# Opening an attention block without barriers: batch 0 first, all weights fetched at once, the filling spread over eight banks

## The chip, the cores and the metric

One core of a Trainium2 chip runs the whole program. Its engines are TensorE (PE: matmuls, with weight loads PEld beside them), VectorE (DVE), ScalarE (ACT), GpSimd (POOL) and SyncE (SP, which issues DMAs). Each runs its own instructions in order and waits on semaphores. The metric is the device time of one execution in microseconds (us); lower is better.

## The reference

One transformer block with adaptive layer norm, on x of 4 batches, 1024 tokens, width 128:

```
mod = (silu(c) @ wmod) -> sa, ca, ga, sb, cb, gb     # six rows of 128 per batch
ga = sign(ga) * max(|ga|, 0.25);  gb likewise
h = layernorm(x) * (1 + ca) + sa
x = x + ga * attention(h)        # 16 heads of 64, causal softmax, q, k, v, o weights 128 x 1024
h = layernorm(x) * (1 + cb) + sb
x = x + gb * experts(h)          # 32 experts, 4 per token, and a shared one
```

## The kernel before, in words

The program is a row of blocks; at the end of each, every engine waits for all the others. The ones that matter here:

- `setup` (lines 129 to 200): SP fetches c and the four batches of x, ACT fetches wmod. DVE forms silu(c) and spreads it over 128 columns (L175), PE makes all six rows of mod for the four batches in 16 matmuls over eight PSUM banks (L197, L198), DVE copies them out (L177, L178), adds 1 to CA and CB and clamps the gates GA and GB (L185 to L190).
- `layernorm_stats` (L203): mean and rstd of all 32 tiles of 128 tokens. DVE takes the sums (L220) and the squares of the first 16 tiles, ACT those of the other 16 (L239), then the square root (L242).
- `attention_weights` (L876): fetches the four weights of 128 x 1024 into the ring `probs_t`. Q, K and V are each split in a high part of 32-bit reduced precision and a low part (ACT L936 and L938, DVE L916 to L922); the output weights are turned by PE (L928) and copied by ACT (L940). POOL writes constants.
- the block of `attention`: SP writes 24 stretches of zeros to DRAM, DVE normalises batch 0 in four operations over its 8 tiles (`h_step`, L719), PE turns h (L484), and then a list of passes runs on every engine (`sequences`).

A pass handles one pair of heads of one batch: 8 pairs by 4 batches, so 32 of them and tails. It has 12 steps. In step i PE does the transposed scores of unit i (`scores_t`, L414, into `ps_st`, two buffers of two banks), ACT their exponential into the ring (L663), POOL the causal mask (L361), DVE the running sum of weights (L822), PE the product with V two steps later (L459, into `ps_o`). In the same steps the next pair is prepared: projections of Q and K in four parts (L377 to L379, into `ps_p`; ACT takes the high part, `high_part` L628 and L631, DVE the low part, `low_part` L741 and L743), and 12 plain scores for the row maxima (`scores`, L430, into `ps_mx`; DVE reduces them, `maxima` L752). DVE then splits the maxima (`split_max`, L765 to L771) and PE turns them (`turn_max`, L442), so that ACT has the shift for the scores (L645). Every second pass also makes V for the next two pairs (`project_v`, through `ps_p`). PSUM's eight banks are `ps_st` (four), `ps_mx` (two), `ps_o`, `ps_p`.

Ahead of pass 0, `one_pass(0, -1, False, True, False, False)` runs the steps with the preparing half alone: the filling. Every projection in it goes through the one bank `ps_p`, every maximum through `ps_mx`. The order in each step is written out by hand; an engine that waits holds up all that is behind it.

## Time and profile before

| | |
|---|---|
| median of 3 runs | 1743.69 us (1742.3 to 1743.79) |
| profiled execution | 1749.7 us, span of its instructions 1747.9 us |
| busy over the span | PE 1475.9 us (84%), DVE 1221.3 (70%), ACT 647.8 (37%), POOL 361.8 (21%) |
| mean granted TensorE clock | 0.920 |

How to read it: the span is cut into stretches by the windows view, which gives each engine's busy time, the granted clock of TensorE (1.00 is 2.4 GHz, 0.50 is 1.2 GHz) and what the DMA engines did. The timeline lists instructions by their start, with their duration and, in brackets, how long the engine sat idle before and what ended that.

### The profile page before, as it was taken

To read this page: it belongs to the slowest core of one execution; us is meant where nothing else is said; L and a number is where in the kernel's file an instruction comes from. 1 tells how busy PE (TensorE), PEld (TensorE's weight loads), DVE (VectorE), ACT (ScalarE), POOL (GpSimd) and SP (SyncE) were. 2 spreads that over 40 slices of the span, in tenths; PEclk is the share of its full clock that TensorE was granted. 3 is DMA by queue.
4 is the path that set the end of the run, shared out by engine and by line. 5 is a ranking of instruction groups with operands and counts; after the bars stand their busy time and mean duration, and the time that the engine had idled before them with its cause. 6 is when DMAs were issued, how large, how long until landed. Compare 5 with 4: busy or idle time off the path is not lost. (4 is left out here: it accounts for less than half of the span.)

```text
span 1747.9 us, 27507 instructions
## 1 busy us (share of the span) xinstructions
PE 1475.9 (84%) x9262; PEld 852.7 (49%) x9263; DVE 1221.3 (70%) x2241; ACT 647.8 (37%) x1058; POOL 361.8 (21%) x537
## 2 busy tenths in 40 slices
PE   1599999999999999999999999999651798989700
PEld 0355455454555545555455554554241687767500
DVE  5566877868777787776877767777568566666752
ACT  2244444444444444444444444444351231111100
POOL 1010000100011000110001100011000677637375
PEclk7599999999999999999999999999775899999855
DMA  2700000000000000000000000000050115546422
GB/s 79 315 1 2 2 2 2 2 1 2 2 1 2 1 2 2 2 2 2 2 2 2 2 2 2 1 2 2 1 146 0 61 52 173 175 135 173 131 75 59
DMA packets 111641, 70.74 MB, mean 40 GB/s; under 512 B 32512, under 2 KB 103712, under 8 KB 111520
## 3 DMA queue, kind: packets, MB, share of 16 engines
q1 hardware_dynamic: 103040, 51.43, 10.1%
q0 software_dynamic: 8192, 16.79, 3.4%
q8 instruction: 75, 1.23, 0.3%
q10 hardware_dynamic: 288, 0.92, 0.2%
q14 instruction: 46, 0.38, 0.1%
HBM read 32.67 MB, written 35.65 MB: 39 GB/s over the span
## 5 line engine op out<-in xcount | busy, mean ns | idle before, releaser
L752 DVE TENSOR_REDUCE part_max<-ps_mx 128x2 f32<-128x1024 f32 (+3 forms) x384 | 367.2, 956 | 223.9 <-PE ps_mx L434 141.9
L663 ACT ACTIVATE probs_t<-ps_st 128x1024 f32<-128x1024 f32 (+3 forms) x384 | 311.9, 812 | 402.8 <-PE ps_st L414 344.1
L361 POOL TENSOR_SCALAR_AFFINE_SELECT probs_t<-probs_t 128x256 f32<-128x256 f32 x256 | 109.7, 428 | 1087.8 <-ACT probs_t L663 1087.8
L459 PE MATMUL ps_o<-probs_t,v_two 128*64 128x512 f32 (+3 forms) x1536 | 330.4, 509 | 0.0
L822 DVE TENSOR_TENSOR sums<-sums,probs_t 128x1024 f32<-128x1024 f32 (+3 forms) x256 | 217.7, 850 | 16.9 <-POOL probs_t L361 16.6
L414 PE MATMUL ps_st<-q_hi,k_hi 64*128 64x512 f32 (+2 forms) x768 | 173.8, 449 | 0.0
L414 PEld LDWEIGHTS ps_st<-q_hi,k_hi 64*128 64x128 f32 x768 | 71.5, 183 | 190.6 <-issue 151.7
L430 PE MATMUL ps_mx<-k_hi,q_hi 64*128 64x512 f32 (+2 forms) x768 | 141.5, 363 | 23.3 <-DVE q_lo L743 16.3
L1319 POOL DMA_INDIRECT sorted_h<-h,slot x128 | 123.2, 962 | 126.8 <-POOLq L991 88.1
L459 PEld LDWEIGHTS ps_o<-probs_t,v_two 128*64 128x64 f32 x1536 | 78.9, 135 | 142.9 <-issue 103.8
L1329 POOL DMA_INDIRECT fetched<-sorted_y,slot x128 | 122.8, 959 | 90.2 <-issue 38.4
L414 PE MATMUL ps_st<-q_hi,k_lo 64*128 64x512 f32 (+2 forms) x768 | 133.8, 344 | 0.0
L414 PE MATMUL ps_st<-shift,ones_r 64*128 64x512 f32 (+2 forms) x768 | 133.8, 344 | 0.0
L414 PE MATMUL ps_st<-q_lo,k_hi 64*128 64x512 f32 (+2 forms) x768 | 133.7, 344 | 0.0
L1399 PE MATMUL ps_b<-gate_up,x_t 128*128 x384 | 117.2, 406 | 12.3 <-issue 8.9
L1470 ACT ACTIVATE silu_b<-ps_b 128x256 f32<-128x256 f32 x96 | 36.9, 384 | 168.6 <-PE ps_b L1399 167.1
L430 PEld LDWEIGHTS ps_mx<-k_hi,q_hi 64*128 64x128 f32 x768 | 74.3, 187 | 45.3 <-issue 21.0
L1399 PEld LDWEIGHTS ps_b<-gate_up,x_t 128*128 128x128 f32 x384 | 58.7, 192 | 42.9 <-issue 41.9
L1529 DVE COPY hid_t<-ps_d 128x256 f32<-128x256 f32 x96 | 40.7, 424 | 55.5 <-PE ps_d L1410 53.1
L479 PE MATMUL ps_p<-ot,wot 128*128 128x512 f32 x128 | 73.9, 660 | 3.9 <-DVE ot L790 3.3
L414 PEld LDWEIGHTS ps_st<-shift,ones_r 64*128 64x128 f32 x768 | 72.7, 185 | 8.7
L414 PEld LDWEIGHTS ps_st<-q_hi,k_lo 64*128 64x128 f32 x768 | 72.4, 185 | 8.4
(222 smaller groups left out, 2351.0 us busy)
## 6 DMA issues: line engine op xcount, KB each, us to landing
sorted_h<-zeros SPq DMA_DIRECT2D x24, 512.0 KB, 5.8
rows<-sorted_h SPq DMA_DIRECT2D x48, 256.0 KB, 3.6
sorted_y<-y_rows SPq DMA_DIRECT2D x48, 256.0 KB, 2.3
xs<-in_L_attn_x_BSE SPq DMA_DIRECT2D x4, 512.0 KB, 7.1
inv_row<-inv_parts SPq DMA_DIRECT2D x128, 4.0 KB
raw<-in_L_ffn_gate_w SPq DMA_DIRECT2D x8, 256.0 KB, 3.2
raw<-in_L_ffn_up_w SPq DMA_DIRECT2D x8, 256.0 KB, 3.8
raw<-in_L_ffn_down_w SPq DMA_DIRECT2D x8, 256.0 KB, 4.2
```

What stands on the lines that cost most here:

```text
L361: nc.gpsimd.affine_select(out=d, in_=d, compare_op=ALU.is_ge, fill=0.0, base=0, pattern=[[0, 2], [1, P]], channel_multiplier=-1).then_inc( ...
L414: last = mm(ps_st[:, u % 2, hd, off:BANK], keys[rows], queries[rows], start=n == 0, stop=n == len(terms) - 1)
L430: last = mm(ps_mx[:, hd, 0:width], queries[rows], keys[rows], start=k == 0, stop=k == len(terms) - 1)
L459: last = mm(ps_o[cols, off:BANK], v_two[:, p // 2 % 2, kb, p % 2, cols], probs_t[:, u % RING, hd, off:BANK], start=(kb == 0), stop=(kb == ...
L479: mm(ps_p[:], wot[:, p, :], ot[:, ch, :], start=True, stop=True).then_inc(op_full, 1)
L663: nc.scalar.activation(probs_t[:, u % RING, :, off:BANK], ps_st[:, u % 2, :, off:BANK], ACT.Exp).then_inc(exp_done, 1)
L752: nc.vector.tensor_reduce(part_max[:, :, m], ps_mx[:, :, 0:n], AX.X, ALU.max, negate=True).then_inc(max_done, 1)
L822: nc.vector.tensor_tensor(total[:, :, off:BANK], before[:, :, off:BANK], slot[:, :, off:BANK], ALU.add).then_inc(added, 1)
L1319: nc.gpsimd.indirect_dma_start(sorted_h[g], bass.IndirectOffsetOnAxis(ap=slot[:, t, j:j + 1], axis=0), h[:, t, :], None).then_inc(scattere ...
L1329: nc.gpsimd.indirect_dma_start(fetched[:, t, j, :], None, sorted_y[g], bass.IndirectOffsetOnAxis(ap=slot[:, g * PT + t, j:j + 1], axis=0)) ...
L1399: last = mm(ps_b[:, k % 2, r * 2 * H:(r + 1) * 2 * H], x_t[:, k % 2, r, :], gate_up[:, expert(both, r), :].rearrange("p a c -> p (a c)"), ...
L1529: nc.vector.tensor_copy(hid_t[:, k % 2], halves(ps_d, k, P)).then_inc(hidt_done, 1)
```

## The change

`setup` and `attention_weights` are gone, and `layernorm_stats` is no longer called ahead of attention. Their work, and that of the filling pass, moves into the attention block, as an `opening` on each of PE, ACT and DVE, with no barrier between.

- SP issues c, batch 0 of x, the four weights and then batches 1 to 3, and after POOL's constants the zeros.
- Only batch 0's statistics are taken in the opening, half on DVE and half on ACT; h is made in two halves. Means of batches 1 to 3 are taken by DVE in steps 0 to 2 of pass 0, their squares by ACT in steps 3 to 10 of it, their square root by ACT in step 1 of pass 1.
- mod's SA and CA are made first, the other four rows are copied out by ACT; CB + 1 and the clamps of the gates go to DVE in pass 0.
- The filling's projections, V and scores are spread over `ps_st`, `ps_mx`, `ps_o` and `ps_p`; scores alternate between `ps_mx` and the first half of `ps_st`. Pass 0's first two units wait until all ten maxima are taken.
- The output weights are turned in steps 6 and 8 of pass 0, through `ps_p`.
- In all passes the plain scores wait for the high part of Q and K (`hi_done`) and no more for the low one (`qk_ready`).
- The table of Exp is no longer loaded by an instruction of its own.

The diff, cut to its core:

```diff
-        setup(nc, sb, sem, xs, mod, ident, x_tok, c, wmod)
-        layernorm_stats(nc, sem, "ln1", xs, mean, rstd)
...
+                sp.dma_start(xs[:, 0:TILES, :], x_tok[:, 0:TILES, :]).then_inc(x_in[0], 16)
+                for to, w, landed in ((k_raw, w_k, k_in), (q_raw, w_q, q_in), (v_raw, w_v, v_in), (o_raw, w_o, o_in)):
+                    sp.dma_start(to, w.rearrange("e h k -> e (h k)")).then_inc(landed, 16)
+                for b in range(1, B):
+                    ts = slice(b * TILES, (b + 1) * TILES)
+                    sp.dma_start(xs[:, ts, :], x_tok[:, ts, :]).then_inc(x_in[b], 16)
+                sp.wait_ge(zero_done, 1)
...
         def sequences(eng, one_pass):
-            one_pass(0, -1, False, True, False, False)
...
                 def scores_t(it, par, u):
...
+                    if u < 2 and it == 0:
+                        wait(max_done, STEPS - M_AT)
+                        wait(qk_ready, 4)
...
-                def scores(it, par, m):
+                def scores(it, par, m, banks=ps_mx):
-                    wait(max_done, it * STEPS + m)
+                    wait(max_done, it * STEPS + m - (it == 0 and 0 < m < STEPS - M_AT))
                     if m in (0, CT, CT + 1):
-                        wait(qk_ready, it * 4 + {0: 2, CT: 3, CT + 1: 4}[m])
+                        wait(hi_done if MAX_TERMS == 1 else qk_ready, it * 4 + {0: 2, CT: 3, CT + 1: 4}[m])
...
+                def modulation():
+                    pe.wait_ge(silu_done, 1)
+                    pe.wait_ge(wm_in, 16)
+                    for b in range(B):
+                        last = mm(ps_mx[:, b // 2, b % 2 * 2 * D:(b % 2 + 1) * 2 * D], silu_rows[:, b, :], wm[:, 0:2 * D],
+                                  start=True, stop=True)
+                    last.then_inc(mod_full, 1)
+                def rest_of_modulation(k):
+                    for b in range(2 * k, 2 * k + 2):
+                        last = mm(ps_st[:, k, b % 2, :], silu_rows[:, b, :], wm[:, 2 * D:6 * D], start=True, stop=True)
+                    last.then_inc(rest_full, 1)
```

PE's opening:

```diff
+                def opening():
+                    modulation()
+                    rest_of_modulation(0)
+                    wait(ident_done, 1)
+                    wait(half_ready, 1)
+                    turn_h(0, ps_o)
+                    rest_of_modulation(1)
+                    wait(h_ready, 1)
+                    turn_h(1, ps_p)
+                    wait(ht_ready, 1)
+                    wait(k_split, 1)
+                    wait(rest_copied, 1)
+                    project(0, 0, 0, ps_st[:, 0, 0, :])
+                    wait(q_split, 1)
+                    project(0, 0, 1, ps_st[:, 0, 1, :])
+                    wait(ident_done, 2)
+                    wait(mod_copied, 1)
+                    scores(0, 0, 0)
+                    wait(v_split, 1)
+                    project_v(0, 0, ps_o)
+                    wait(ht_ready, 2)
+                    wait(rest_copied, 2)
+                    project(0, 0, 2, ps_st[:, 1, 0, :])
+                    project(0, 0, 3, ps_st[:, 1, 1, :])
+                    wait(qk_ready, 2)
+                    scores(0, 0, 1, ps_st[:, 0])
+                    project_v(0, 1, ps_p)
+                    scores(0, 0, 2)
+                    scores(0, 0, 3, ps_st[:, 0])
+                    wait(v_done, 1)
+                    project_v(0, 2, ps_o)
+                    scores(0, 0, 4)
+                    scores(0, 0, 5, ps_st[:, 0])
+                    wait(v_done, 2)
+                    project_v(0, 3, ps_p)
+                    wait(v_done, 3)
+                    turn_max(0, 0, ps_o)
+                    for m in range(6, STEPS - M_AT):
+                        scores(0, 0, m, ps_st[:, 0] if m % 2 else ps_mx)
```

In PE's pass:

```diff
+                        if it == 0 and i in (6, 8):
+                            turn_output_weights(i // 2 - 3)
```

ACT's opening:

```diff
-                nc.scalar.preload_act_table(ACT.Exp)
...
+                def opening():
+                    act.dma_start(wm[:], wmod).then_inc(wm_in, 16)
+                    act.wait_ge(c_in, 16)
+                    nc.scalar.activation(den[:], ct[:], ACT.Exp, scale=-1.0).then_inc(c_exp, 1)
+                    wait(mean_done, 1)
+                    squares(0, range(CT, TILES))
+                    act.wait_ge(k_in, 16)
+                    nc.scalar.copy(w_hi[:, KEYS], k_raw).then_inc(k_cast, 1)
+                    act.wait_ge(var_done, 1)
+                    nc.scalar.activation(var[:, 0:TILES], var[:, 0:TILES], ACT.Sqrt).then_inc(root_done, 1)
+                    act.wait_ge(q_in, 16)
+                    nc.scalar.copy(w_hi[:, QUERIES], q_raw).then_inc(q_cast, 1)
+                    rest_out(0)
+                    ht_high(0, 0, ps_o[:])
+                    rest_out(1)
+                    ht_high(0, 1, ps_p[:])
+                    act.wait_ge(v_in, 16)
+                    nc.scalar.copy(wv_hi[:], v_raw).then_inc(v_cast, 1)
+                    high_part(0, 0, 0, ps_st[:, 0, 0, :])
+                    high_part(0, 0, 1, ps_st[:, 0, 1, :])
+                    v_out(0, 0, 0, ps_o)
```

In ACT's pass:

```diff
                         if cur:
                             exponentials(it, i)
+                        if it == 0 and 3 <= i < 3 + TILES:
+                            for b_sq in range(1, B):
+                                squares(b_sq, [t for t in range(TILES) if 3 + ((b_sq - 1) * TILES + t) // 3 == i])
+                        if it == 1 and i == 1:
+                            act.wait_ge(var_done, 2)
+                            nc.scalar.activation(var[:, TILES:ALL], var[:, TILES:ALL], ACT.Sqrt).then_inc(root_done, 1)
+                        if it == 0 and i in (6, 8):
+                            output_weights_out(i // 2 - 3)
```

DVE's opening, behind silu:

```diff
+                def opening():
+                    dve.wait_ge(x_in[0], 16)
+                    step(nc.vector.tensor_reduce(mean[:, 0:TILES], xs[:, 0:TILES, :], AX.X, ALU.add))
...
+                    step(nc.vector.tensor_tensor(part, part, part, ALU.mult))
+                    step(nc.vector.tensor_reduce(var[:, 0:CT], part, AX.X, ALU.add))
+                    dve.wait_ge(squares_done, CT)
...
+                    nc.vector.tensor_copy(mod[:, :, SA:CA + 1, :].rearrange("p b r d -> p b (r d)"), both
+                                          ).then_inc(mod_copied, 1)
+                    dve.wait_ge(root_done, 1)
+                    step(nc.vector.reciprocal(rstd[:, 0:TILES], var[:, 0:TILES]))
+                    dve.wait_ge(mod_copied, 1)
+                    step(nc.vector.tensor_scalar(mod[:, :, CA, :], mod[:, :, CA, :], 1.0, None, ALU.add))
+                    for ch in range(CH):
+                        ts = slice(ch * CT, (ch + 1) * CT)
+                        for t in range(ch * CT, (ch + 1) * CT):
+                            last = nc.vector.tensor_scalar(h[:, t, :], xs[:, t, :], mean[:, t:t + 1], rstd[:, t:t + 1],
+                                                           ALU.subtract, ALU.mult)
+                        step(last)
+                        step(nc.vector.tensor_tensor(h[:, ts, :], h[:, ts, :], row(0, CA, CT), ALU.mult))
+                        nc.vector.tensor_tensor(h[:, ts, :], h[:, ts, :], row(0, SA, CT), ALU.add
+                                                ).then_inc(h_ready if ch else half_ready, 1)
+                        if ch == 0:
+                            dve.wait_ge(k_cast, 1)
+                            nc.vector.tensor_tensor(w_lo[:, KEYS], k_raw, f32(w_hi[:, KEYS]), ALU.subtract
+                                                    ).then_inc(k_split, 1)
...
+                    low_part(0, 0, 1, ps_st[:, 0, 1, :])
+                    maxima(0, 0)
+                    dve.wait_ge(v_cast, 1)
+                    nc.vector.tensor_tensor(wv_lo[:], v_raw, f32(wv_hi[:]), ALU.subtract).then_inc(v_split, 1)
+                    low_part(0, 0, 2, ps_st[:, 1, 0, :])
+                    maxima(0, 1, ps_st[:, 0])
+                    low_part(0, 0, 3, ps_st[:, 1, 1, :])
+                    for m in range(2, STEPS - M_AT):
+                        maxima(0, m, ps_st[:, 0] if m % 2 else ps_mx)
+                        if m == CT - 1:
+                            split_max(0, 0)
```

In DVE's pass:

```diff
                     for i in range(STEPS):
+                        if it == 0 and i < B - 1:
+                            means(i + 1)
+                        if it == 0 and i == 3:
+                            dve.wait_ge(rest_copied, 2)
+                            nc.vector.tensor_scalar(mod[:, :, CB, :], mod[:, :, CB, :], 1.0, None, ALU.add
+                                                    ).then_inc(gate_steps, 1)
+                        if it == 0 and i >= 6:
+                            for n in range(2 * (i - 6), 2 * (i - 6) + 2):
+                                gates(n)
+                        if it == 1 and i == 0:
+                            dve.wait_ge(squares_done, CT + (B - 1) * TILES)
+                            nc.vector.tensor_scalar(var[:, TILES:ALL], var[:, TILES:ALL], 1.0 / D, EPS, ALU.mult, ALU.add
+                                                    ).then_inc(var_done, 1)
+                        if it == 1 and i == 2:
+                            dve.wait_ge(root_done, 2)
+                            nc.vector.reciprocal(rstd[:, TILES:ALL], var[:, TILES:ALL]).then_inc(rstd_done, 1)
```

`means(b)` is a sum over the batch's 8 tiles and two scalings by 1/128; `gates(n)` is the n-th of the twelve clamping operations of before, each waiting for the one ahead of it; `squares` is one ACT square per tile, with its sum.

## Rows read from the trace of the kernel before

**Rows 1.** Windows by stage: stretch, its length, busy us by engine, PEclk, DMA share.

```profile
0.00:6.58 6.58, 0.00 (x0) 0.01 (x2) 0.94 (x4) 1.49 (x2) 0.69 (x6) 1.00 0.64 166
6.58:14.60 8.02, 8.00 (x16) 4.19 (x16) 0.00 (x0) 0.00 (x0) 0.00 (x0) 1.00 0.70 175
14.60:39.40 24.80, 0.00 (x0) 0.00 (x0) 23.05 (x26) 7.78 (x34) 0.00 (x0) 0.58 0.00 0
39.40:58.10 18.70, 3.94 (x16) 3.14 (x16) 9.87 (x9) 5.39 (x6) 4.48 (x13) 0.50 0.70 265
58.10:90.19 32.09, 22.29 (x74) 13.27 (x75) 12.58 (x17) 4.79 (x9) 0.00 (x0) 0.50 0.74 304
90.19:122.24 32.05, 31.16 (x201) 16.41 (x200) 22.57 (x31) 14.93 (x21) 3.29 (x8) 0.94 0.00 1
90.19:107.47 17.28, 16.39 (x104) 9.43 (x104) 9.97 (x17) 8.10 (x12) 1.66 (x4) 0.90 0.00 0
107.47:122.24 14.77, 14.77 (x100) 6.98 (x98) 12.60 (x15) 6.83 (x10) 1.63 (x4) 1.00 0.01 1
```

**Rows 2.** Landing times of x's four batches, then of the four weights.

```profile
DMA to landing us min/median/max: 5.7/7.1/8.3
...
DMA to landing us min/median/max: 5.0/5.6/6.7
```

**Rows 3.** Timeline of the opening: start us, duration us, instruction.

```profile
16.94 1.23 DVE L178 COPY mod<-ps_mod 128x1024 f32<-128x1024 f32 x1
...
19.12 0.43 DVE L185 TENSOR_SCALAR sign<-mod 128x512 f32<-128x512 f32 x1
...
20.05 0.69 DVE L187 TENSOR_TENSOR size<-size,mod 128x512 f32<-128x512 f32 x1
...
26.22 2.29 DVE L220 TENSOR_REDUCE mean<-xs 128x16 f32<-128x2048 f32 x1 [0.53 <-PEq L143]
...
28.54 0.17 DVE L222 TENSOR_SCALAR ln_neg_mean<-mean 128x16 f32<-128x16 f32 x1
...
28.75 0.40 ACT L239 ACTIVATE ln_mid<-xs,ln_neg_mean 128x128 f32<-128x128 f32 x1 [23.29 <-DVE ln_neg_mean L222]
...
35.03 1.28 ACT L242 ACT_TABLE_LOAD   x1
...
44.53 1.05 ACT L936 CAST w_hi<-probs_t 128x1024 fp32r<-128x1024 f32 x1 [5.62 <-DMA probs_t<-in_L_attn_w_k]
...
45.60 1.22 DVE L916 TENSOR_TENSOR w_lo<-probs_t,w_hi 128x1024 fp32r<-128x1024 f32 x1 [6.32 <-ACT w_hi L936]
...
55.58 1.97 PE L484 MATMUL ps_st<-ident,h 128*128 128x128 f32 x8 [8.87 <-DVE h L719]
```

**Rows 4.** Timeline: a projection in the filling, and one in pass 0.

```profile
58.10 0.80 PE L377 MATMUL ps_p<-ht_hi,w_hi 128*128 128x512 f32 x1 [0.55 <-DVE ht_lo L724]
...
59.79 0.59 ACT L628 CAST k_hi<-ps_p 128x512 fp32r<-128x512 f32 x1 [1.61 <-PE ps_p L379]
...
95.48 0.50 PE L377 MATMUL ps_p<-ht_hi,w_hi 128*128 128x512 f32 x1
...
96.49 0.60 ACT L631 ACTIVATE q_hi<-ps_p 128x512 fp32r<-128x512 f32 x1 [0.66 <-PE ps_p L379]
```

**Rows 5.** Windows of the filling, the maxima's line (L752) alone: DVE busy.

```profile
58.10:90.19 32.09, 9.04 (x10) 0.50 0.74 304
```

**Rows 6.** Timeline of pass 1, step 2: DVE, and PE behind it.

```profile
127.92 0.69 DVE L743 SCALAR_TENSOR_TENSOR q_lo<-ps_p,q_hi 128x512 fp32r<-128x512 f32 x1 [0.16 <-ACT q_hi L631]
...
128.76 0.39 PE L430 MATMUL ps_mx<-k_hi,q_hi 64*128 64x256 f32 x2 [0.47 <-DVE q_lo L743]
...
128.93 0.17 DVE L771 TENSOR_TENSOR turned_max<-least,turned_max 128x8 fp32r<-128x8 f32 x1
...
129.24 0.63 PE L442 MATMUL ps_p<-ident,turned_max 128*128 128x128 f32 x4
```

**Rows 7.** The scores' line (L430): idle before it, us and times.

```profile
  DVE q_lo L743: 18.4, 33
```

317 lines of the change are left out of this document (149 added, 168 removed).

## The prediction

> **What bounds the kernel now.** I read the stage windows first, because the chain of waits on the page only follows the end of the program (expert lines, POOL gathers) and says nothing of the opening. The windows [rows 1] show an opening of 90.2 us before TensorE starts the first unit of attention's pass 0, in which TensorE works 8.0 + 3.9 + 22.3 = 34.2 us. From then on TensorE is the bound: 31.2 of the 32.05 us of pass 0 are busy, with DVE at 22.6 and ACT at 14.9. So what comes off the front of pass 0 comes off the whole, as nothing later waits for a fixed hour. Three stretches of the opening are serial: 24.8 us (14.60 to 39.40) with no matmul at all, where DVE finishes the modulation and takes the statistics of all four batches; 18.7 us, where the four projection weights are only now fetched, and split, and batch 0 is normalised; and 32.1 us of filling, where TensorE is busy 22.3 us at a granted clock of 0.50 and DVE 12.6 us, because each projection goes PE, ACT, DVE, PE through the one bank ps_p and each maximum goes PE, DVE, PE through one pair ps_mx.
>
> **The opening, step by step.** Times are from the start of the span; durations of a half-size operation are half of the row's, plus a little.
>
> Fetches: SP now issues c, batch 0 of x, then K, Q, V, output weights, then batches 1 to 3. Before, the quickest batch of x landed 5.7 us after its issue and the weights 5.0 to 6.7 us after theirs [rows 2]. Batch 0 was the first issued and keeps its place, so I put it at 7.0 us, and the weights behind it at the spacing of the old fetch, 1.2 us each: 8.3 to 12. They are first needed at 10 (K) and 21 (V); the loads have slack. The 24 zeroing writes move to about 17 to 47 us and nothing in attention waits for them.
>
> To h: silu is ready at 6.5 as before. DVE then takes the sum of 1024 elements (half of 2.29, 1.2 us), two scalings, three 512-wide operations at 0.69 and the scale of the variance: 7.0 to 11.1. ACT squares the other four tiles meanwhile at 0.40 each [rows 3] and casts K (1.05), to 11.3, then loads the Sqrt table (1.28): root at 12.8. PE makes SA and CA, a third of its 8.0 us, from 6.6 to 10.1 at the latest, so that DVE's copy of 1024 elements out of PSUM (1.23) falls in the wait for the root. Reciprocal, CA + 1 (0.43): 13.5. Each half of h is four scalings of one tile (not in the trace; between 0.17, a 16-wide operation, and 0.43, a 512-wide one; I take 0.2, the short end, as they are 128 wide) and two of 0.69: 2.3 us. First half 15.8, w_lo of K (1.22) 17.1, second half 19.4.
>
> To the first score: PE turns half 0 (half of 1.97 at half clock [rows 3]) and does the rest of the modulation; ht_hi, ht_lo and the Q split end by 22. Projection K0 runs 20.2 to 21.2 and Q0 21.5 to 22.4 at the full clock (95.48 to 96.49 in the trace is one projection up to ACT's start, 1.0 us; at half clock 58.10 to 59.79, 1.7 us) [rows 4]. Score 0 waits only for ACT's high part: 23.2.
>
> The filling: ten maxima take DVE 9.04 us [rows 5]; with eight banks scores alternate between ps_mx and ps_st, so that the next score is ready when DVE ends one maximum. Added to them on DVE, from 22.5 on: four low parts at 0.69, the V split 1.22, two splits of the maximum; PE has 4 V projections and 2 projections among them. At the full clock: maximum 0 ends 24.4, the V split 25.6; PE, held by that split, makes V 0 and both projections by 27.8, ACT takes the high parts, DVE Q1's low part to 28.7, maximum 1 to 29.4, K1's low part 30.1, maxima 2 and 3 to 32.4, the split of the maximum 32.8, maxima 4 and 5 to 34.5; score 6, behind V 3 and the turning on PE, is there at 35.1, and maxima 6 to 9 (1.23, 0.69, 1.23, 0.96) end at 39.4. Pass 0's first unit, which now waits for the last, starts there. With PE at half clock from 22 on, where DVE waits for PE at almost every score: V split 25.8, projections 30.1, maximum 1 31.4, maximum 3 34.8, V 2 and score 4 35.6, maximum 5 37.3, V 3, turning and score 6 39.6, maximum 9 44.0. At half clock from the first h on, it is 46. The clock: 1.00 in the windows up to 14.60, 0.58 on average over the 24.8 us without a matmul, 0.50 after [rows 1]; now PE idles only from 12.4 to 15.9, so the clock should outlast that, but from 22 to 25.7 PE waits for the V split and DVE, so I expect it to fall there; I take 43.5, a little under 44.0, as PE's dense stretch behind the V split may win it back for a while; 90.2 - 43.5 = **46.7 us gained**, bounds 44 and 51. Pass 0 begins at half clock in both.
>
> **What is moved into passes 0 and 1.** Pass 0, DVE: three means at 1.2 + 2 x 0.17 and gaps, 1.65 each, in steps 0 to 2; CB + 1, 0.46; twelve gate operations (8 x 0.43 + 4 x 0.69, with gaps 6.6) in steps 6 to 11. PE gets eight transposes (1.2), ACT 24 squares (9.3, three a step beside one exponential; it has 17 us idle). Steps 6 to 11 before were 14.77 us with DVE busy 12.60 [rows 1]: idle 2.2, so 6.6 of gates overrun by 4.4. The mean of step 1 stands between K's low part and the last maximum, and behind it wait Q's low part, the split maximum and PE's turning of it: about 1.2 us late; the mean of step 2 delays the first maximum of the next pair, which PE's second score waits for: about 1 us more, of which some is absorbed. Together **5.5 us lost**; bounds 3.5 (steps 0 to 5 hide theirs, as DVE idles there 17.28 - 9.97 = 7.3 us) and 13.2 (everything exposed: 4.95 + 0.46 + 6.6 + 1.2).
>
> Pass 1: the square root of batches 1 to 3 stands on ACT in step 1, between an exponential and Q's high part. It needs a Sqrt table and then the Exp table again, 1.28 us each [rows 3]. The first stands in the chain of projection, q_hi, q_lo and turned maximum, on which PE already stalls 0.47 us a pass [rows 6]; the second in front of exponential 2 and the shift that PE's lane sums wait for. I take **1.5 us lost**, one load and the root, the rest beside PE's work; bounds 0 and 2.6 (both loads). By the Trainium skill (ScalarE: Activation LUTs, What ACT_TABLE_LOAD costs) a switch of set also pays a drain and comes to about 2.66 us; no row here separates the drain from the wait that follows a load. By that the pass would lose about 4.2, and the sum below would be 1704.
>
> **Every pass:** PE's first score of the next pair now waits for q_hi, not q_lo. The idle put down to q_lo is 18.4 us over 33 places [rows 7], but the very next thing on PE is to turn the maxima, which waits for DVE's split after q_lo. That ends 129.10 and PE starts turning at 129.24 [rows 6], so only 0.08 us a pass is free: **2.5 us gained** over 31 passes; bounds 0 and 18.4.
>
> The gaps at the three barriers are inside the 46.7. The later stages are untouched. Sum: -46.7 + 5.5 + 1.5 - 2.5 = -42.2 us. The profiled execution took 1749.7 us (span 1747.9), 6.0 above the median of 1743.7; I take the difference off the median: **1701.5 us**.
>
> **Rivals.** (a) The clock holds through the opening: start at 39.4 and pass 0's first 3.4 us at full clock: 4.1 + 1.7 better, 1695.7. For it: the stretch without a matmul shrinks from 24.8 us to 3.5. Against it: the filling before ran 32 us at 69% busy and stayed at 0.50 [rows 1]. Chance 0.12.
> (b) The q_lo stall vanishes in all passes: 15.9 better, 1685.6. Against it: the 129.10 above. 0.07.
> (c) DVE's extra work in pass 0 is fully exposed and pass 1 pays both loads: 7.7 + 1.1 worse, 1710.3. For it: DVE takes its work in order, and PE waits for its maxima one by one; against it: DVE's idle in the first half. 0.12.
> (d) The fetches share the engines and batch 0 of x lands with all else: 4.5 MB at the 300 GB/s of the filling's window is 15 us from about 2, so 10 later, less 2 for steps that then run dense: 1709.5. Against it: the first batch issued was the quickest before. 0.04.
> (e) Slower: DVE's stalls in pass 0 keep PE from the full clock, and it runs passes 0 and 1 at 1.2 GHz: some 30 us more for each, 60 in all, 18 worse than before: 1761. For it: the filling never got the clock. It outweighs the gain from 1.4 passes at half clock on. Against it: at half clock a pass is 60 us of PE work against 34 of DVE, so PE would not idle, and without idling it had the full clock early in pass 0 (0.94 over the pass). 0.02.
>
> **How the numbers follow.** My forecast holds 0.63, with its own range 1693 to 1710 from the bounds of the terms. A range of 1690 to 1713 takes in (a), (c) and (d) and leaves out (b), (e) and the tails of the first, about 0.18. A difference of 0.2% (3.5 us) is what a measurement tells from none. Faster 0.97 (all but (e) and an unforeseen cost of 40 us), the same 0.01, slower 0.02.
>
> **What would show it.** PE's first unit of pass 0 near 43.5 us, with no barrier gap before it; batch 0 of x landed at 7; the granted clock at 0.5 somewhere between 22 and 39; pass 0 about 37.5 us long with DVE over 90% busy in its second half; two table loads in pass 1 with PE idle before the turned maximum there, and that idle named after the turned maximum, not q_lo, in later passes. A start of pass 0 after 50, or passes 0 and 1 over 45 us each, would make me wrong.

## The result, and the profile after

The changed kernel takes 1703.48 us (median of 4 runs, 1703.19 to 1705.13) against 1743.74 us for the kernel before (4 runs, 1742.3 to 1745.79): a ratio of 0.9766, 95% interval 0.975 to 0.9781. The prediction was 1701.5 us with a range of 1690 to 1713. The profiled execution took 1703.47 us, with a span of 1701.71.

Cut at the first unit of each pass on TensorE (PE) and at the last exponential of attention, the two profiled executions compare so (us):

| stretch | before | after | difference | forecast |
|---|---|---|---|---|
| opening, to the first unit of pass 0 | 90.19 | 40.86 | -49.33 | -46.7 |
| pass 0 | 32.05 | 35.67 | +3.62 | +5.5 |
| pass 1 | 37.64 | 40.72 | +3.08 | +1.5 |
| passes 2 to 31 | 1081.10 | 1081.01 | -0.09 | -2.5 (with pass 1) |
| all behind attention | 506.96 | 503.44 | -3.5 | 0 |

The first four come to -42.7, against a forecast of -42.2. So the sum was right and its terms were not: they are off by -2.6, -1.9, +1.6 and +2.4, and that these cancel is luck. By the medians the gain is 40.3 us, as the profiled execution of before lay 6.0 us above its median.

The windows of the kernel after, by stage, answer [rows 1]. Columns: stretch, its length, busy us by engine (x instructions), granted clock of PE, share of the DMA engines, GB/s.

```profile
0.00:7.07 7.07, 0.00 (x1) 0.02 (x2) 1.67 (x4) 1.49 (x2) 5.00 (x19) 1.00 0.69 171
7.07:23.35 16.28, 10.51 (x31) 6.06 (x31) 14.66 (x28) 10.13 (x19) 0.00 (x0) 1.00 1.07 382
23.35:40.86 17.51, 13.00 (x68) 8.95 (x69) 11.98 (x17) 5.30 (x8) 0.00 (x0) 0.81 1.03 417
...
40.86:59.33 18.47, 16.39 (x103) 9.31 (x104) 14.54 (x27) 9.68 (x23) 1.72 (x4) 0.91 0.33 134
59.33:76.53 17.20, 16.74 (x108) 7.86 (x106) 16.96 (x26) 14.66 (x48) 3.69 (x4) 1.00 0.01 1
...
76.53:117.25 40.72, 39.18 (x244) 20.48 (x242) 28.70 (x50) 19.83 (x28) 3.25 (x8) 0.96 0.01 1
117.25:151.40 34.15, 33.54 (x221) 16.86 (x220) 25.55 (x38) 16.07 (x23) 3.34 (x8) 1.00 0.02 2
```

The 24.8 us without a matmul and the 18.7 us of fetching and splitting are now one stretch of 16.3 us, in which VectorE (DVE) is the bound: 14.66 us of it busy. The filling takes 17.5 us, not 32.1, and its mean clock is 0.81, not 0.50. Pass 0 is cut in two here, at its step 6: the second half holds DVE busy for 16.96 of 17.20 us.

The timeline of the opening of the kernel after (start us, duration us, instruction, idle before it and what ended that) answers [rows 3] and [rows 4]:

```profile
5.16 0.96 POOL L328 MEMSET zeros<- 128x1024 f32 x1
5.24 0.90 DVE L942 TENSOR_SCALAR den<-den 128x4 f32<-128x4 f32 x1 [5.24 <-ACT den L718]
...
7.35 1.22 DVE L947 TENSOR_REDUCE mean<-xs 128x8 f32<-128x1024 f32 x1 [0.34 <-DMA xs<-in_L_attn_x_BSE]
...
11.40 1.28 ACT L724 ACT_TABLE_LOAD   x1
...
20.47 0.50 PE L342 MATMUL ps_st<-ht_hi,w_hi 128*128 128x512 f32 x1
...
23.35 0.38 PE L398 MATMUL ps_mx<-k_hi,q_hi 64*128 64x256 f32 x2 [0.78 <-ACT q_hi L654]
...
25.60 0.58 PE L342 MATMUL ps_o<-wv_hi,ht_hi 128*128 128x256 f32 x1 [1.65 <-DVE wv_lo L990]
...
40.86 0.50 PE L382 MATMUL ps_st<-q_hi,k_hi 64*128 64x512 f32 x2 [1.44 <-DVE part_max L836]
```

Batch 0 of x is there at 7.35 (forecast 7.0), the first projection starts at 20.47 (20.2), the first score at 23.35 (23.2), and PE's V projection behind the V split at 25.60 (25.6). On the chain up to here no step is off by more than 0.4 us; beside it, silu was ready at 7.01 and not at 6.5, which had room. What follows depends on the clock: it was at its lower level, 1.2 GHz, from 24.63 to 31.45, back at 2.4 GHz to 41.69, and at the lower again to 45.11, behind the waits of PE for the last maxima (the last is the 1.44 us above).

Step 2 of pass 1 in the kernel after, same view, answers [rows 6]:

```profile
81.64 1.28 ACT L757 ACT_TABLE_LOAD   x1
...
82.94 0.22 ACT L757 ACTIVATE var<-var 128x24 f32<-128x24 f32 x1
83.06 0.58 ACT L654 ACTIVATE q_hi<-ps_p 128x512 fp32r<-128x512 f32 x1
...
83.79 0.38 PE L398 MATMUL ps_mx<-k_hi,q_hi 64*128 64x256 f32 x2 [0.77 <-ACT q_hi L654]
...
84.14 1.28 ACT L688 ACT_TABLE_LOAD   x1
...
84.68 0.17 DVE L855 TENSOR_TENSOR turned_max<-least,turned_max 128x8 fp32r<-128x8 f32 x1
...
85.00 0.63 PE L410 MATMUL ps_p<-ident,turned_max 128*128 128x128 f32 x4 [0.61 <-DVE turned_max L855]
```

The first table load and the root stand in front of q_hi, and PE waits 0.77 us for that and 0.61 us for the turned maximum. Then the granted clock fell to 0.5 from 86.07 to 89.48.

### The profile page after: what moved, and what is told of

Its sections match the earlier page's. It is cut to its first block and busy times, and to the rows that moved or that the text cites. A ratio compares the mean times of both kernels' runs of the same rounds, so it can differ in the third digit from the quotient of the medians.

```text
span 1701.7 us, 27530 instructions
## 1 busy us (share of the span) xinstructions
PE 1461.5 (86%) x9262; PEld 843.8 (50%) x9263; DVE 1212.7 (71%) x2256; ACT 656.7 (39%) x1089; POOL 362.9 (21%) x537
## 5 line engine op out<-in xcount | busy, mean ns | idle before, releaser
L836 DVE TENSOR_REDUCE part_max<-ps_mx 128x2 f32<-128x256 f32 (+1 forms) x379 | 363.1, 958 | 207.5 <-PE ps_mx L402 134.5
L906 DVE TENSOR_TENSOR sums<-sums,probs_t 128x1024 f32<-128x1024 f32 (+3 forms) x256 | 218.1, 852 | 17.1 <-POOL probs_t L305 16.6
L398 PE MATMUL ps_mx<-k_hi,q_hi 64*128 64x256 f32 (+1 forms) x758 | 134.3, 350 | 6.4 <-DVE part_max L836 4.3
```

The costliest lines, as they stand in the source:

```text
L398: last = mm(banks[:, hd, 0:width], queries[rows], keys[rows], start=k == 0, stop=k == len(terms) - 1)
L836: nc.vector.tensor_reduce(part_max[:, :, m], banks[:, :, 0:n], AX.X, ALU.max, negate=True).then_inc(max_done, 1)
L906: nc.vector.tensor_tensor(total[:, :, off:BANK], before[:, :, off:BANK], slot[:, :, off:BANK], ALU.add).then_inc(added, 1)
```

## The experiments

Each kernel is the one after with the edit shown, but the first. One table serves all (us; cut as above; "pass 2 at" is the sum of the first three). Every row is one profiled execution, and the time is its own but for "all four":

| kernel | opening | pass 0 | pass 1 | pass 2 at | passes 2-31 | behind | time |
|---|---|---|---|---|---|---|---|
| before, again | 88.90 | 31.67 | 37.64 | 158.21 | 1081.14 | 506.5 | 1747.7 |
| after | 40.86 | 35.67 | 40.72 | 117.25 | 1081.01 | 503.4 | 1703.5 |
| late root | 41.03 | 35.66 | 38.08 | 114.76 | 1081.03 | 506.1 | 1703.7 |
| one pair | 47.80 | 36.27 | 40.74 | 124.81 | 1081.04 | 506.4 | 1714.0 |
| q_lo again | 40.85 | 36.50 | 39.22 | 116.58 | 1081.14 | 506.2 | 1705.7 |
| gates spread | 40.86 | 36.05 | 40.31 | 117.22 | 1081.67 | 505.9 | 1706.5 |
| means spread | 39.37 | 36.01 | 39.12 | 114.51 | 1082.10 | 505.6 | 1703.9 |
| port free | 42.27 | 35.71 | 40.74 | 118.72 | 1081.00 | 510.0 | 1711.5 |
| PE's order | 39.37 | 36.49 | 39.24 | 115.11 | 1080.99 | 506.3 | 1704.1 |
| filler | 39.37 | 34.51 | 40.73 | 114.61 | 1080.93 | 503.2 | 1700.6 |
| root, gates, order | 40.08 | 36.08 | 37.63 | 113.79 | 1081.63 | 505.4 | 1702.5 |
| all four | 39.99 | 33.79 | 37.64 | 111.42 | 1081.60 | 505.6 | 1699.87 (5 runs) |
| x first | 45.16 | 35.73 | 40.75 | 121.64 | 1080.90 | 506.5 | 1710.8 |

What one execution can tell depends on the clock. At the full clock a stage that the edits leave alone repeats closely: the second half of pass 0 takes 17.20 or 17.21 us in all eight kernels that leave it as it is in after. The opening doesn't: six kernels (after, "late root", "q_lo again", "gates spread", "means spread", "filler") have the same code in it up to score 7 at the least, and pass 0 starts at 39.37 to 41.03 in them, with the clock low in different places.

**Before, again** (no edit).

> The kernel before, unchanged, for a second profiled execution. The first profiled execution of it took 1749.7 us, 6.0 above the median of its timed runs; that of the changed kernel agreed with its own median. Theory A: the extra 6 us lie in the stages behind attention (from the last exponential on it was 507.0 us, against 503.5 in the changed kernel) and are chance: the opening again 90.2 us, pass 0 32.05, pass 1 37.6, and the stretch behind the last exponential 502 to 505. Theory B: the change really made the later stages 3.5 us faster: that stretch again 507 or more.

Measured: the opening came out 1.3 us shorter and the passes the same to 0.4 us. The stretch behind attention took 506.5 us, outside the 502 to 505 of theory A and under the 507 of theory B, so this run alone doesn't tell them apart. But that stretch, which no kernel here alters, took from 503.2 to 510.0 us over all fourteen executions profiled, so 3.5 us there show nothing of the change. The column "pass 2 at" is free of it, and what follows goes by that; between the two executions of before it differs by 1.7 us (159.88 and 158.21). The windows of one such stretch in the kernel after and in "port free" (each cut from the last exponential plus 32.3 and 32.5 us on) show how:

```profile
1230.56:1310.55 79.99, 32.03 (x198) 24.15 (x198) 57.85 (x192) 27.20 (x76) 0.00 (x0) 0.67 0.28 80
```

```profile
1232.24:1317.52 85.28, 38.54 (x198) 29.83 (x198) 58.05 (x192) 27.62 (x76) 0.00 (x0) 0.60 0.26 75
```

The same 198 matmuls took PE 32.0 us at a mean clock of 0.67 and 38.5 us at 0.60, while DVE's time is the same to 0.2 us.

**Late root.** The square root of batches 1 to 3 goes from step 1 of pass 1 to step 8, its reciprocal from step 2 to step 10.

```diff
-                        if it == 1 and i == 1:
+                        if it == 1 and i == 8:
                             act.wait_ge(var_done, 2)
...
-                        if it == 1 and i == 2:
+                        if it == 1 and i == 10:
                             dve.wait_ge(root_done, 2)
```

> The square root of batches 1 to 3 moved in pass 1 from step 1 to step 8 on ScalarE (its reciprocal from step 2 to step 10 on VectorE); both table loads stay. Theory A: pass 1's 3.1 us loss (40.7 against 37.6 us) is the first load standing between projection and q_hi, and the drop of the clock for 3.4 us that the stall brings: pass 1 37.6 to 38.3 us, the clock at full right through it, the whole 2.4 to 3.1 us faster. Rival: what costs is the loads as such, wherever they stand, because exponentials wait behind them: pass 1 stays at 40 or more.

Measured: pass 1 takes 38.08 us instead of 40.72, and the clock stays full through it:

```profile
76.69:114.76 38.07, 37.31 (x244) 19.90 (x242) 28.89 (x50) 19.92 (x28) 3.34 (x8) 1.00 0.01 2
```

By steps of pass 1, each from the start of a unit to the start of the next (us), with two kernels that come further down:

| kernel | step 0 | step 2 | step 3 | the other nine |
|---|---|---|---|---|
| before | 2.83 | 4.12 | 2.56 | 28.13 |
| after | 3.25 | 6.43 | 2.89 | 28.14 |
| late root | 3.26 | 4.12 | 2.56 | 28.15 |
| PE's order | 3.26 | 5.30 | 2.55 | 28.13 |
| root, gates, order | 2.83 | 4.12 | 2.55 | 28.13 |

The place of the loads costs, not the loads: in step 8 they cost 0.02 us. The 0.4 us that stay in step 0 go with the gates, as the last row shows. The whole time shows nothing of it, as the stages behind attention took 2.7 us more in that execution.

**One pair.** The filling's scores all go into ps_mx, as before the change.

```diff
-                        scores(0, 0, m, ps_st[:, 0] if m % 2 else ps_mx)
+                        scores(0, 0, m)
```

> In the opening all ten scores go through ps_mx again, each waiting for the maximum before it, as in the old filling; projections and V stay spread over the other banks. Theory A: alternating the scores hides PE's matmuls and both hand-offs, some 0.8 to 0.9 us for each of the nine scores behind the first, less what the V projections hide anyway: pass 0 starts at 44 to 47 us and not 40.9. Rival: the gain of the filling comes from the projections' banks alone, DVE being bound by its own work: pass 0 starts within 1 us of 40.9.

Measured: pass 0 starts at 47.80, 6.9 us later, and later than the 44 to 47 of theory A. In the filling the scores waited 6.4 us for maxima; in the kernel after, over both pairs of banks, they waited 1.3 us. The lines of the view by line, first "one pair" (26 to 48 us), then after (23 to 41 us); idle before us stands last:

```profile
L398 PE MATMUL ps_mx<-k_hi,q_hi 64*128 64x512 f32 (+2 forms) x18 | 5.3, 581 | 6.4 <-DVE part_max L836 6.4
```

```profile
L398 PE MATMUL ps_mx<-k_hi,q_hi 64*128 64x512 f32 (+2 forms) x10 | 2.3, 460 | 1.8 <-DVE part_max L836 1.0 <-ACT q_hi L654 0.8
L398 PE MATMUL ps_st<-k_hi,q_hi 64*128 64x256 f32 (+2 forms) x10 | 2.2, 433 | 0.4 <-DVE part_max L836 0.3
```

The other 1.8 us go with the clock, which was at 0.5 from 38.15 to 51.81 there, behind those waits; no run takes the two apart.

**q_lo again.** From the scores for pass 1 on, which are made in pass 0, the first score waits for q_lo, as before the change.

```diff
-                        wait(hi_done if MAX_TERMS == 1 else qk_ready, it * 4 + {0: 2, CT: 3, CT + 1: 4}[m])
+                        wait(hi_done if it == 0 else qk_ready, it * 4 + {0: 2, CT: 3, CT + 1: 4}[m])
```

> From pass 0 on the plain scores of the next pair wait for the low part of Q and K again, as before; in the opening they keep waiting for the high part. Theory A: the turning of the maxima behind that score is bound by DVE's split alone, so the wait only moves: passes 2 to 31 take the same within 0.5 us in sum, and the idle is put down to q_lo in front of the score. Rival (the forecast's term): 0.08 us a pass, 2.5 us slower in sum.

Measured: passes 2 to 31 take 1081.14 us against 1081.01. The waits of PE from pass 2 to the end of attention (us in total, times, longest), first in this kernel, then in the kernel after, answer [rows 7]:

```profile
PE ps_mx L398 <- DVE q_lo L827: 13.6, 29, 0.5
...
PE ps_p L410 <- DVE turned_max L855: 0.9, 1, 0.9
```

```profile
PE ps_p L410 <- DVE turned_max L855: 18.7, 30, 0.9
```

The wait has moved one instruction on and grown. It is worth nothing, because PE starts to turn the maxima when DVE's chain ends, whichever wait PE stood at before. Pass 1 took 39.22 us here, but not through this edit: the clock did not fall in it, as in "PE's order", which leaves the wait alone.

**Gates spread.** The gates' twelve DVE operations go from steps 6 to 11 of pass 0 to passes 1 to 6, two a pass, and their scratch to two buffers idle then.

```diff
-                        if it == 0 and i >= 6:
-                            for n in range(2 * (i - 6), 2 * (i - 6) + 2):
-                                gates(n)
+                        if 1 <= it <= 6 and i in (3, 5):
+                            gates(2 * (it - 1) + (i == 5))
```

> One part of the pass 0 bill is taken out: the gates' DVE work (twelve calls that stood in steps 6 to 11 of pass 0) goes one call each into steps 3 and 5 of passes 1 to 6, and its scratch moves to two buffers that are idle then. Theory A (pass 0 is long because DVE is nearly full in it, and PE waits there for maxima that come late): pass 0 falls by 1 to 2 us from 35.7, passes 1 to 6 grow by less than 0.3 us each, as DVE has room in them, and the total falls by 1 to 2 us. Rival B (pass 0 loses its time to the clock and to the fill over eight banks, whatever DVE does): pass 0 stays within 0.5 us of 35.7, and the total within 0.7 us of after.

Measured: pass 0 36.05 us, 0.4 more. That looks like rival B, but the clock was not the same: 0.91 over the pass, against 0.95 in after. The wait of the scores for maxima fell from 2.8 to 2.0 us (38 to 80 us). The halves tell the two apart. The first has all of the low clock (6.83 us of it, against 3.41) and takes 19.54 us, against 18.47; the second, at the full clock in both, falls from 17.20 to 16.52, and step 0 of pass 1 from 3.25 to 2.83. So the gates' place is worth 1.1 us, of which 0.7 is paid again in passes 2 to 31: neither theory's sum, as A took 1 to 2 us off the whole and B nothing. "Filler" and "all four", below, show the same with the clock full in both.

**Means spread.** The sums of batches 1 to 3 go from steps 0 to 2 of pass 0 into step 5 of passes 0, 1 and 2, one batch in each, the squares into steps 6 to 9 of the same passes, the root into pass 3.

```diff
-                        if it == 0 and i < B - 1:
-                            means(i + 1)
+                        if it < B - 1 and i == 5:
+                            means(it + 1)
```

> The other part of the bill: the column sums of batches 1 to 3 go from steps 0 to 2 of pass 0 into step 5 of the pass before each batch, their squares into four steps of the same pass, and the square root of batches 1 to 3 with its two table loads from pass 1 to step 8 of pass 3. Theory A (DVE's means at the head of pass 0 hold back the maxima that PE waits for): pass 0 falls by 1 to 2 us from 35.7, pass 1 comes to 37.6 to 38.1 as in the run with the late root, passes 2 and 3 together grow by under 1 us, and the total falls by 3 to 5 us. Rival B (the work costs its price wherever it stands, since ACT or DVE sets every pass): what passes 0 and 1 give back, passes 2 and 3 take, and the total stays within 1 us of after.

Measured: pass 0 took 36.01 us, against 36.49 in "PE's order", which had the same start and clock (39.37, and 0.5 to 45.75 and 45.49). So it gave back 0.5 us: the first half fell from 19.29 to 18.21, and the second, where batch 1 now stands, rose from 17.20 to 17.81. Pass 1 took 39.12 with no table load in it, since it now carried a batch of its own (its step 6 took 4.48 us and not 3.43), and passes 2 to 31 1.1 us more. What was spread was paid where it went, as rival B had it.

**Port free.** GpSimd's memset of the zeros waits for the first V projection.

```diff
+                pool.wait_ge(v_full, 1)
                 nc.gpsimd.memset(zeros[:], 0.0).then_inc(zero_done, 1)
```

> GpSimd's memset of the zeros, which ran from 5.16 to 6.12 us after the span's start, is held back until the weights of V have landed (about 11.4); the first VectorE operation (0.90 us there, 0.17 us for its like elsewhere) is left alone. Theory A (the two engines' operations hold each other up when they run side by side): the first VectorE operation takes 0.15 to 0.25 us; the zero writes start later. As x of batch 0 lands at 7.3 us in any case, the opening changes by less than 0.5 us. Rival B (the long first operation is something of VectorE's start, whatever GpSimd does): it still takes 0.8 to 1.0 us.

The wait that the edit adds is for the first V projection (the memset ran at 28.8) and not for the landing of V's weights, which the expectation named; the memset was out of the way in either case. Measured: the first VectorE operation took 0.17 us instead of 0.90.

```profile
5.40 0.17 DVE L943 TENSOR_SCALAR den<-den 128x4 f32<-128x4 f32 x1 [5.40 <-ACT den L719]
```

It gained nothing: silu was ready 0.5 us earlier, and DVE then waited for x, which landed at 7.73. The opening came out 1.4 us longer, with the clock at 0.5 in other places.

**PE's order.** In the opening PE's projections 2 and 3 and scores 1 and 2, and DVE's work for them, go ahead of the V split and the V projections.

```diff
                     scores(0, 0, 0)
-                    wait(v_split, 1)
-                    project_v(0, 0, ps_o)
                     wait(ht_ready, 2)
...
                     scores(0, 0, 1, ps_st[:, 0])
+                    scores(0, 0, 2)
+                    wait(v_split, 1)
+                    project_v(0, 0, ps_o)
                     project_v(0, 1, ps_p)
-                    scores(0, 0, 2)
```

> In the opening the V split of DVE goes behind the maxima of the first scores, and PE's V projections behind scores 1 and 2, so that PE no longer stands 1.65 us at 25.6 for the split. Theory A (PE's order sets the opening's length from there on): pass 0 starts 1.0 to 3 us earlier than at 40.86, at 38 to 40. Rival B (the eight banks fill at the speed of DVE's maxima, and the split only moves behind others of them): it starts within 0.7 us of 40.86. Where the granted clock takes another course between 24 and 45 us, the length is compared by the busy time of the engines and not by the start alone.

Measured: pass 0 starts at 39.37, 1.5 us earlier, inside what theory A expected. But "means spread" and "filler" start at 39.37 too with after's order. What the three share is a clock that was at its full level from 22 to 38 us at the least. So the 1.5 us are the clock's, and the order is worth nothing that shows.

```profile
23.35:39.37 16.02, 10.40 (x68) 7.03 (x69) 12.57 (x18) 6.19 (x10) 0.00 (x0) 0.98 1.02 417
39.37:75.86 36.49, 34.31 (x208) 17.96 (x208) 31.63 (x52) 24.34 (x70) 5.42 (x8) 0.92 0.22 88
75.86:115.11 39.25, 37.72 (x245) 19.94 (x244) 28.73 (x50) 19.82 (x28) 3.25 (x8) 1.00 0.02 1
```

The third line is of use: a pass 1 with after's table loads and no fall of the clock takes 39.25 us. PE stalls in it as in after, 0.78 us for q_hi and 0.62 us for the turned maximum.

**Filler.** 18 matmuls whose result nobody reads fill PE's idle time behind scores 7 and 9.

```diff
                         scores(0, 0, m, ps_st[:, 0] if m % 2 else ps_mx)
+                        if m in (7, 9):
+                            wait(v_done, 4)
+                            for n in range(2 if m == 7 else 4):
+                                split_matmul(ps_p[:, 0:2 * P], ht_hi[:, 0:P], ht_lo[:, 0:P], wv_hi[:, 0:2 * P],
+                                             wv_lo[:, 0:2 * P])
```

> After's kernel with 18 more matmuls on PE at the end of the opening: two groups of three (128x256, a projection of V whose result nobody reads) behind score 7 and four such groups behind score 9, into a bank that is free then, where PE stood 0.99 and 1.44 us for maxima. They lie in PE's idle time by their busy time at full clock (0.14 us each by the 128x256 ones of rows 33.20 to 33.56 of after's timeline, so 0.7 and 1.4 us). Theory A (the granted clock fell at 41.69 because PE stood idle in the last microseconds of the opening, and half of those 3.41 us is what pass 0 lost): the clock keeps to 1.00 from some point before 41 us to the end of pass 0, and pass 0 is 33.5 to 34.5 us instead of 35.67. Rival B (pass 0 is set by DVE, so PE's clock does not matter there): pass 0 stays within 0.5 us of 35.67, whatever the clock does. Where the opening's own falls stand in another place than in after, the start of pass 1 is compared (76.53).

Measured: pass 0 took 34.51 us, and the clock stayed full from 21.86 to 83.30.

```profile
23.35:39.37 16.02, 12.62 (x86) 9.21 (x86) 12.56 (x18) 6.25 (x10) 0.00 (x0) 1.00 1.02 417
39.37:73.88 34.51, 31.87 (x210) 16.34 (x209) 31.39 (x52) 24.36 (x70) 5.40 (x8) 1.00 0.23 92
...
56.68:73.88 17.20, 16.76 (x109) 7.85 (x107) 16.96 (x26) 14.67 (x48) 3.68 (x4) 1.00 0.01 1
```

"PE's order" is the control: the same start, and the clock at its lower level from 38.66 to 45.49, as PE idled there; pass 0 was 36.49. So 6.1 us of low clock in pass 0 cost it 2.0 us, and the 3.41 us in after 35.67 - 34.51 = 1.2 us: about a third, where the expectation took half. That PE's idle time brings the fall doesn't hang on one execution: the clock fell between 38.15 and 45.84 in all ten changed kernels without the filler, and not there in the two with it. The opening's own gain of 1.5 us is not the filler's: the clock's low stretch lay at 15.04 to 21.86 here, ahead of it.

**Root, gates, order**, three of the edits above in one kernel, and **all four**, with the filler too.

> Three edits at once: the square root of pass 1 in step 8 (2.6 us less in pass 1 when alone), the gates over passes 1 to 6 (1.0 us less idle time of PE in pass 0 when alone), and PE's other order in the opening (start of pass 0 1.5 us earlier when alone). Theory A (the gains stand in different places and add up): pass 2 starts at 112.5 to 114, against 117.25 in after and 114.76 with the root alone. Rival B (they share one slack, PE's balance with DVE over opening and pass 0, so that what one gives back the next waits for): pass 2 starts at 114.3 to 115.

> The three edits and the filler matmuls together. Theory A (a granted clock that holds over the opening's end is worth its half of the low stretch in pass 0): pass 2 starts at 111 to 113, and the kernel takes 1698 to 1700 us in the median, 4 to 6 us less than after, a ratio to before of 0.973 to 0.975. Rival B (the filler changes nothing, the rest as its own theories say): pass 2 starts at 113 to 115, and the median is 1700.5 to 1702.5.

Measured: pass 2 starts at 113.79 and at 111.42. The windows of both, first without the filler:

```profile
23.35:40.08 16.73, 11.60 (x68) 8.21 (x68) 12.66 (x18) 5.83 (x10) 0.00 (x0) 0.90 1.03 417
40.08:76.16 36.08, 34.01 (x209) 18.14 (x210) 27.17 (x41) 24.15 (x70) 3.26 (x8) 0.91 0.20 79
76.16:113.79 37.63, 37.02 (x244) 19.90 (x243) 28.64 (x51) 19.93 (x28) 3.35 (x8) 1.00 0.01 2
```

```profile
39.99:73.78 33.79, 31.17 (x209) 16.27 (x208) 27.30 (x41) 24.16 (x70) 3.35 (x8) 1.00 0.22 86
...
57.30:73.78 16.48, 16.05 (x108) 7.78 (x106) 12.87 (x15) 14.46 (x48) 1.63 (x4) 1.00 0.01 1
```

Two kernels that differ by the filler alone: the opening is the same (40.08, 39.99), and pass 0 falls from 36.08 to 33.79 as its clock goes from 0.91 to 1.00. And with the clock full in both, the gates' place is worth 34.51 - 33.79 = 0.7 us in pass 0, all in the second half (17.20 to 16.48), and 0.4 us in step 0 of pass 1 (3.25 to 2.84). All four together: 1699.87 us in the median (1698.74 to 1704.47), a ratio to before of 0.9736 (0.9719 to 0.9753) beside after's 0.9766. By the trace 5.8 us come off ahead of pass 2, and the gates give 0.6 back in later passes. The medians differ by 3.6 us, the two intervals overlap a little, and the two were not timed side by side; the trace is the better witness here.

**x first.** All of x is issued ahead of the weights.

```diff
-                sp.dma_start(xs[:, 0:TILES, :], x_tok[:, 0:TILES, :]).then_inc(x_in[0], 16)
-                for to, w, landed in ((k_raw, w_k, k_in), (q_raw, w_q, q_in), (v_raw, w_v, v_in), (o_raw, w_o, o_in)):
-                    sp.dma_start(to, w.rearrange("e h k -> e (h k)")).then_inc(landed, 16)
-                for b in range(1, B):
+                for b in range(B):
...
+                for to, w, landed in ((k_raw, w_k, k_in), (q_raw, w_q, q_in), (v_raw, w_v, v_in), (o_raw, w_o, o_in)):
+                    sp.dma_start(to, w.rearrange("e h k -> e (h k)")).then_inc(landed, 16)
```

> The one part of the change undone that sets the order of the fetches: all four batches of x are issued ahead of the four weights. By after's landings (x of batch 0 at 7.3, then K 8.9, Q 10.2, V 11.4, output weights 12.7, the other batches 14.5, 16.3 and 17.9 us after the span's start) K's weights then land at 13 to 14 us. Theory A (the order matters through one place: ScalarE's cast of K's weights, 1.03 us, stands in its queue ahead of the square root's table load, which began at 11.40): the load begins at 14.0 to 15.0, and pass 0 starts 2.5 to 3.7 us later than 40.86, at 43.4 to 44.6, give or take what the granted clock does in between. Rival B (x of batch 0 is all that matters and the rest is hidden): pass 0 starts within 1 us of 40.86.

Measured: ScalarE stands 3.47 us for K's weights, and the table load of the root behind that cast starts at 14.71 instead of 11.40:

```profile
13.65 1.04 ACT L721 CAST w_hi<-probs_t 128x1024 fp32r<-128x1024 f32 x1 [3.47 <-DMA probs_t<-in_L_attn_w_k]
14.71 1.28 ACT L723 ACT_TABLE_LOAD   x1
```

Pass 0 starts at 45.16, 4.3 us later, and a little later than the 43.4 to 44.6 of theory A: 3.3 from here, the rest with a clock at 0.5 in 17.1 us of the opening, not 6.8. So the order of the fetches was a part of the gain, through ScalarE's queue.

## Why the prediction came out, point by point

The total came out by errors that cancel: the opening and pass 0 were put too dear, pass 1 too cheap, and a gain was counted in every pass that isn't there.

**The opening: right up to the first score, mis-sized behind it.** Every step on the chain to 25.6 us stands within 0.4 us. For the filling the prediction had two ends, 39.4 at the full clock and 44.0 at half clock from 22 us on. The first is what "filler" shows: 39.37. Where the clock would go it put rightly for this execution (a fall between 22 and 39), but took it to stay down up to pass 0; it came back at 31.45. The term that failed is that choice of 43.5: measured 40.86, and 39.37 to 41.03 in the six kernels that share this code. In four of these the clock fell behind 22 us as expected (24.63 to 27.21), in two it had been low from 15 to 21.9 and then held, so the fall in the profiled execution was in part luck. What the runs take back of the opening's 49 us is the second pair of banks (6.9) and the order of the fetches (4.3); the rest, no barriers and the statistics of one batch and not four, is read from the windows and the timeline, and no run undoes it.

**Pass 0: first half right, second half wrong.** Steps 0 to 5 were to lose 1.1 us (5.5 less 4.4) and lost 18.47 - 17.28 = 1.2, with the clock alike (0.91 and 0.90); "means spread" gets 1.1 of them back by moving the means and the squares out of these steps. Steps 6 to 11 were to lose 4.4, as 6.6 us of gates stand against 2.2 us of idle DVE; they lost 17.20 - 14.77 = 2.4, and for the most part not by the gates. With the gates gone ("all four") the half still takes 16.48. What it lost besides is the eight transposes of the output weights, 1.31 us of PE time in that half, which the prediction named and did not put on the path: 14.77 + 1.31 = 16.1, and a wait of PE for ScalarE's sum_row, 0.3 us, is nearly all the rest. The gates cost 0.7 us here and 0.4 in step 0 of pass 1, 1.1 in place of 4.4. DVE's busy time in the half grew from 12.60 to 16.96 us, by 4.4 and not 6.6: the twelve operations last 6.1 us, without the gaps that the prediction added; 0.8 us of the growth is lost in more overlap of consecutive operations (below); and 0.9 us of DVE's other work slipped behind the end of the pass (one maximum less falls in pass 0, 11 and not 12). So DVE ended the pass behind, while PE waited for a maximum for only 0.3 us in that half. That the transposes cost their full time is read from this sum; no run moves them.

**Pass 1: the stall right, the clock missing.** The steps of pass 1 (table under "late root") split the 3.1 us. Step 2 with the loads and a full clock takes 5.30 us ("PE's order"), without them 4.12 ("late root"): 1.2 us for the stall, where the prediction had 1.5. Step 0 holds 0.4 us of the gates. The other 1.5 us, in steps 2 and 3, are the fall of the granted clock behind the stall (6.43 + 2.89 against 5.30 + 2.55), and the prediction had no term for it. The fall came in six of the eight kernels that have the root in step 1 (40.3 us and more in pass 1), not in the other two, and in none of the four that have it elsewhere. The stall alone does not bring it: "PE's order" has the same waits and "q_lo again" one of 1.5 us, both without a fall. What decides between them stays open, and a stall without a table load was not tried. The Trainium skill (ScalarE: Activation LUTs, What ACT_TABLE_LOAD costs) has about 1.28 us for the load and 1.38 for a drain; the trace agrees on the first, and shows the next operation of ScalarE 0.02 us behind the load's end (81.64 + 1.28, then 82.94). So no drain stands there, and the 4.2 us by that page are not what the loads cost.

**q_lo: wrong.** 2.5 us were put on 0.08 us a pass between the end of DVE's split and PE's start; the two times that the prediction gives for it lie 0.14 us apart. That gap is no wait that could go: PE starts 0.14 us after the end of the turned maximum before [rows 6] and 0.15 after it now (84.68 + 0.17, then 85.00). It is what the hand-over takes.

**The profile's offset: right to leave out, and a matter of executions.** The difference was taken off the median because before's profiled execution lay 6.0 us above it. That is no property of profiling: after's own lies at its median (1703.47, 1703.48). Single executions of before, profiled or not, took 1742.3 to 1750.9 us. Behind attention the profiled one took 507.0 us, after's 503.4, out of the 503.2 to 510.0 that this stretch takes in any kernel here, and up to pass 2 it took 1.7 us more than the second one. Against "before, again" the first three stretches gain 41.0 us and not 42.6, for a forecast of 39.7.

**The rivals.** (a), a clock that holds through the opening, was half right: it fell, but for 6.8 us only, and "filler", whose clock was low ahead of 22 us alone, met the 39.4 of (a). (b) is refuted by "q_lo again", (c) by pass 0's second half, (d) by x's landing at 7.35, and (e) by a clock of 0.95 and 0.96 over passes 0 and 1.

## What to carry to other kernels

Before a wait is priced by its idle time, look at what the waiting engine does next: where that waits for a later link of the same chain, as the turned maxima here, taking the wait away moves it and gains nothing. Work that is moved into full passes is paid in the engine that is full there, and its place within the pass decides the price: the same two table loads cost 1.2 us in front of q_hi, more where the clock fell behind them, and nothing that shows seven steps on. Before work is priced by what is left of an engine's idle time, look who waits for that engine: 6.1 us of gates on a full DVE cost 1.1 us, and 1.3 us of transposes on PE, the bound, by the sum above all of theirs. And a short idle stretch of TensorE in front of a long dense one has a price of its own, the clock behind it; matmuls for nobody in that stretch were worth 2.0 and 2.3 us in pass 0 against kernels with 6.1 and 6.8 us of low clock in it, and 1.2 us against after with 3.4.

## What the runs showed of the hardware that was not expected

A small VectorE operation waited for GpSimd. The 128x4 TENSOR_SCALAR began at 5.24 while GpSimd's memset ran from 5.16 to 6.12, and ended at 6.14. In "x first" it began at 5.50, took 0.64 us and ended at 6.14 again, behind the same memset; without the memset it took 0.17. So it is held to the memset's end, not slowed. The Trainium skill (SBUF — State Buffer, SBUF: two separate sides) says that GpSimd shares a pair of ports with VectorE operations in a two-port mode, or with two inputs in SBUF where GpSimd reads SBUF, and that whoever starts first holds the pair for the whole instruction. The three runs agree on the holding; in which mode this operation ran, none of them shows.

Consecutive VectorE operations overlap in the trace. In the second half of pass 0 the rows of DVE add up to 18.5 us and cover 17.0; in the kernel before it is 13.3 and 12.6. A sum over durations is too high by that where an engine is full.
